# Layer 0's mask added by a matmul for two of four heads, and a new order of normalisations and shifts on GpSimd

## The chip, the cores and the metric

The kernel runs on one core of a Trainium2 chip. The core has five engines that run beside each other: TensorE (PE in the profile; PEld is its loading of the stationary operand), VectorE (DVE), ScalarE (ACT), GpSimd (POOL) and SyncE (SP, which here only starts DMA transfers). Each runs its own instructions strictly in the order in which they were written, and they wait for each other by semaphores. The metric is the time of one execution on the device in microseconds (us), smaller is better.

## The reference

The input x holds 128 graphs of 128 nodes with 256 features, adj says for each graph which nodes are neighbours. Six attention layers follow one another, each with a residual and a layer norm. Cut to what matters:

```python
def layer0(x, adj):                        # 8 heads of 32 features
    q, k, v = [(x @ W + b).reshape(b_, n, 8, 32) for W, b in ...]
    scores = einsum('bnhd,bmhd->bhnm', q, k) / sqrt(32)
    scores = where(adj == 0, -inf, scores)  # one mask for all heads
    h = einsum('bhnm,bmhd->bnhd', softmax(scores), v).reshape(b_, n, 256)
    return layer_norm(h @ Wo + bo + x) * gamma + beta
# layer 1: one head of 256 features, the same form
# layers 2 to 5: one head, q and k of 128 features, x itself times Wc as values
```

All of it is float32.

## The kernel before

**Groups, items, slots.** The graphs go through in 64 groups of two (`G = 2`). Work on a group in one of the layers 1 to 5 is an item; layer 0 of a group is cut into steps. Each engine runs one loop over slots `i`, -12 to 335. A slot holds at most one item (`item(i)`), and five slots in a row hold one item of each of the five layers, of five different groups (`PERIOD = 5`): slots with `i % 5 == 0` start layer 1, 1 layer 5, 2 layer 4, 3 layer 3, 4 layer 2. The steps of layer 0 hang on the same slots: `due(i, lead)` gives the group whose layer 0 is over `lead` slots later. So one new group enters every five slots, and the five slots are what the prediction calls a period.

**Layer 0 within a period.** `score0` (L444) computes the scores of eight heads in the slot of lead 6 (`i % 5 == 4`). A head has 32 features, so PE computes four heads at once in four quarters of its rows: head `quad * 4 + j` uses rows 32j to 32j+31 and writes to PSUM bank `unit_bank[j]`, where the two graphs and two quads of one j lie side by side, 4 times 128 columns. For each j there follow: `row_max0` on VectorE (L773), which adds the mask to the 128 scores of a head, writes the sum to `scores0` in SBUF and finds its minimum (scores are kept negated, so the mask adds +2^100), one fused instruction and one read of its accumulator for each of the four 128-column pieces; `exp0` on ScalarE (L631), four exponentials with their row sums; `reciprocal0` on VectorE; `normalise_probs0` on POOL (L966), two multiplications; `transpose_probs0` on PE (L461), back into `unit_bank[j]`; `move_probs0T` on ScalarE. The four j are spread over slots: score0, row_max0(0) and (1) and exp0(0) in slot 4 of a period, exp0(1), row_max0(2) and (3), exp0(2) and PE's transposes of j = 0 in the next slot, those of j = 1 and 2 in the one after, j = 3 in the next.

**An item.** `transpose_x` (L503) turns x round by four matmuls with the identity into `qk_bank`; it waits for x (POOL's shift, `x_ready`) and for `qk_ready`, ScalarE's having moved the last item's q and k out of that bank (`move_qk`, L661). ScalarE and VectorE split the result into a high and a low half (`split_hi` L652, `split_lo` L806), `project_qk` and `project_v` multiply by weights in three products each, `score`, `row_max`, `softmax`, `transpose_probs`, `context` follow, and in the slot after next `add_residual` (L834) and `statistics` (L856) on VectorE, `find_rstd` (L958) on POOL, `normalise` (L867) on VectorE, `scale` (L977) and `shift` (L985) on POOL, which write x for the next layer, or `x_out` for layer 5. SP stores `x_out`.

**What sets the order.** The order on each engine is written out by hand in its slot loop (PE L560, ScalarE L700, VectorE L888, POOL L993, SP L378). POOL's loop before, for the steps concerned: `normalise_probs0` of j = 0 is due at lead 6, behind `scale` of the item and ahead of its `shift`; the shift of a layer 5 item comes two slots behind its scale (`i - 4`), behind `normalise_probs0` of j = 1. `RESULTS` (L87) lists the order in which POOL's shifts raise `x_ready`, so that PE and SP know what count to wait for.

Of the kernel before, what the change touches and what calls it, by code (L numbers as in the profile page):

```python
# [7 lines left out]
BF16 = mybir.dt.bfloat16  # L8
# [47 lines left out]
LAST = PERIOD * (GROUPS - 1) + STEP * (LAYERS - 2) + 4  # L56
# [30 lines left out]
RESULTS = [n for i in SLOTS for n in ([("item", i - 4)] if item(i - 4) and item(i - 4)[0] == LAYERS - 1 else []) +  # L87
# [33 lines left out]
def gnn_stack(nc: bass.Bass, x_in, xT_in, adj_in, w_in, rows_in, cols_in, eye_in, out):  # L121
# [12 lines left out]
    with ctx:  # L134
# [5 lines left out]
        eye = sb("eye", [P])  # L140
        late_weights = sb("late_weights", [CHUNK])
# [12 lines left out]
        scores0 = sb("scores0", [QUAD, G, QUADS, N])  # L154
# [63 lines left out]
        w0_lo_ready = sem("w0_lo_ready")  # L218
        fused_in_psum = sem("fused_in_psum")
# [118 lines left out]
        def _(sp):  # L338
# [39 lines left out]
            for i in SLOTS:  # L378
                if i == -3:
                    sp.wait_ge(fused_in_psum, 2)  # L380
                    load_chunk(3, later_loaded[1])
                if (group := due(i, 12)) is not None and group + LOADS < GROUPS:
                    sp.wait_ge(x0T_lo_ready, group + 1)
                    load_x0T(group + LOADS)
                if (group := due(i, 8)) is not None and group + LOADS < GROUPS:
                    sp.wait_ge(mask_ready, group + 1)
                    load_adj(group + LOADS)
                if (group := due(i, 2)) is not None and group + LOADS < GROUPS:
                    sp.wait_ge(y_ready, G * (NORM_AT["group", group] + 1))
                    load_x0(group + LOADS)  # L390
                if item(i - 4) and item(i - 4)[0] == LAYERS - 1:
                    store(item(i - 4)[1])
# [4 lines left out]
        def _(pe):  # L397
# [46 lines left out]
            def score0(group):  # L444
# [4 lines left out]
                if group > 0:  # L449
                    pe.wait_ge(headsT_lo_ready, group)  # L450
                    pe.wait_ge(y_ready, G * (NORM_AT["group", group - 1] + 1))
                for g in range(G):
                    for quad in range(QUADS):
                        for j in range(QUAD):
                            r = j * HD
                            mm = pe.matmul(unit_bank[j][:, (g * QUADS + quad) * N:(g * QUADS + quad + 1) * N],
                                           q0T[r:r + HD, quad, g], k0T[r:r + HD, quad, g], start=True, stop=True,
# [3 lines left out]
            def transpose_probs0(group, j):  # L461
                if group == 0 and j == 0:
                    pe.wait_ge(eye_loaded, 16)
# [141 lines left out]
        def _(act):  # L605
# [25 lines left out]
            def exp0(group, j):  # L631
                act.wait_ge(negmax0_ready, after_unit(group, j))
                for g in range(G):
                    for quad in range(QUADS):
                        e = act.activation(probs0[:, j, g, quad], scores0[:, j, g, quad], ACT.Exp, scale=-1.0,  # L635
# [110 lines left out]
        def _(dve):  # L746
# [26 lines left out]
            def row_max0(group, j):  # L773
                dve.wait_ge(scores0_in_psum, group + 1)
                dve.wait_ge(mask_ready, group + 1)
                for g in range(G):
                    for quad in range(QUADS):
                        at = (g * QUADS + quad) * N
                        m = dve.tensor_tensor_reduce(scores0[:, j, g, quad], unit_bank[j][:, at:at + N],  # L779
                                                     mask[:, group % HELD, g], 1.0, LARGEST, ALU.add, ALU.min,  # L780
                                                     negmax0[:, j, g, quad:quad + 1])
                m.then_inc(negmax0_ready, 1)
# [100 lines left out]
            for n, name in enumerate(FIRST_WEIGHTS):  # L883
                dve.wait_ge(w0_hi_ready, n + 1)
                split_weight(first_weight(name).start, KD * D,
                             staged(0)[:, first_weight(name)]).then_inc(w0_lo_ready, 1)

# [50 lines left out]
        def _(pool):  # L938
# [54 lines left out]
            for i in SLOTS:  # L993
                if (group := due(i, 4)) is not None:
                    normalise_probs0(group, 2)
# [10 lines left out]

                if item(i - 4) and item(i - 4)[0] == LAYERS - 1:
                    shift(("item", i - 4))
# [5 lines left out]
                if (group := due(i, 6)) is not None:  # L1014
                    normalise_probs0(group, 0)
# [49 lines left out]
```

## Time and profile before

| | us |
|---|---|
| median of 3 runs | 2372.79 |
| lowest, highest | 2372.15, 2373.63 |
| the profiled execution | 2373.63 |
| its span, first to last instruction | 2371.7 |

| engine | busy us | share of the span |
|---|---|---|
| PE | 2256.2 | 95% |
| PE loading weights | 2133.2 | 90% |
| POOL | 1837.9 | 77% |
| VectorE | 1763.8 | 74% |
| ScalarE | 1618.6 | 68% |

The granted clock of TensorE is 0.988 of full speed over the span. DMA moves 29 GB/s on average. Busy is the time in which at least one instruction of the engine runs; of matmuls, which overlap, it is their union. Since the kernel repeats the same five slots some 60 times, the timeline of one repetition tells more than any sum over the span: the rows below are mostly from one such repetition in the middle.

### The profile page before, as it was taken

The page shows a single profiled execution, that of the slowest core. Times are in us where ns is not written, and L with a number is a line of the kernel's source. Part 1 is how long each engine was busy: PE and PEld are TensorE (multiplying, and loading weights), DVE is VectorE, ACT ScalarE, POOL GpSimd, SP SyncE. Part 2 cuts the span into 40 slices and gives each one's busy share as a digit, 9 for nine tenths or more (in the row PEclk, how much of TensorE's full clock was granted, in tenths as well). Part 3 has the DMA queues.
Part 4 walks back from the last instruction along what each step waited for, and adds up shares of the span by engine and source line. Part 5 has one row for each costly group of instructions (what it writes and reads, how often), then busy time and mean ns, then how long its engine had stood idle before and what let it go on. Part 6 is the DMA issues. An engine that isn't in the chain of part 4 may idle for free.

```text
span 2371.7 us, 59559 instructions
## 1 busy us (share of the span) xinstructions
PE 2256.2 (95%) x20624; PEld 2133.2 (90%) x20624; DVE 1763.8 (74%) x7696; ACT 1618.6 (68%) x5515; POOL 1837.9 (77%) x2437
## 2 busy tenths in 40 slices
PE   6799999999999999999999999999999999999985
PEld 6799999999999999999999999999999999999874
DVE  4677877877777777877877877777777777777763
ACT  5667767767767767767767766766766776776742
POOL 3578878878878878878878878878878878878863
PEclk8999999999999999999999999999999999999997
DMA  4000000100100100000010000000010010010000
GB/s 150 23 24 24 31 28 24 31 28 24 30 28 24 30 28 26 28 28 26 27 28 28 26 28 28 26 28 28 26 28 28 26 28 28 26 29 19 13 10 14
DMA packets 38747, 68.77 MB, mean 29 GB/s; under 512 B 4400, under 2 KB 12848, under 8 KB 37936
## 3 DMA queue, kind: packets, MB, share of 16 engines
q1 hardware_dynamic: 38448, 64.97, 8.9%
q8 instruction: 165, 2.70, 0.5%
q14 instruction: 134, 1.10, 0.2%
HBM read 48.18 MB, written 16.78 MB: 27 GB/s over the span
## 4 chain that ended last, share of the span: by engine, by line
PE 80%; DVE 8%; ACT 7%; POOL 2%; issue 2%; DMA 0%; POOLq 0%; SPq 0%; DVEq 0%
PE value_bank L411 17%; PE qk_bank L403 16%; PE context_bank L556 9%; PE unit_bank L411 8%; PE unit_bank L403 7%; PE qk_bank L510 7%; PE score_bank L540 5%; ACT probs L635 5%; PE unit_bank L467 5%; PE unit_bank L479 3%; DVE scores L779 2%; PE score_bank L537 2%; PE score_bank L547 2%; DVE xT_lo L813 2%; DVE scores L819 1%
## 5 line engine op out<-in xcount | busy, mean ns | idle before, releaser
L982 POOL TENSOR_TENSOR x<-y,rows 128x512 f32<-128x512 f32 x320 | 410.9, 1284 | 200.2 <-DVE y L872 200.1
L872 DVE TENSOR_SCALAR y<-y,mv,rstd 128x256 f32<-128x256 f32 x768 | 320.5, 459 | 212.3 <-POOL rstd L964 211.8
L657 ACT CAST xT_hi<-qk_bank 128x512 fp32r<-128x512 f32 x320 | 187.4, 586 | 403.5 <-PE qk_bank L510 403.5
L635 ACT ACTIVATE probs<-scores,negmax 128x128 f32<-128x128 f32 x1024 | 399.3, 394 | 86.6 <-DVE negmax L779 86.6
L988 POOL TENSOR_TENSOR x<-x,rows 128x512 f32<-128x512 f32 x320 | 412.8, 1290 | 20.4
L403 PE MATMUL qk_bank<-xT_hi,w_lo 128*128 128x256 f32 x1280 | 411.1, 321 | 14.7 <-DVE xT_lo L813 14.5
L411 PE MATMUL value_bank<-w_lo,xT_hi 128*128 128x256 f32 x1280 | 393.3, 307 | 0.0
L403 PE MATMUL qk_bank<-xT_lo,w_hi 128*128 128x256 f32 x1280 | 362.8, 283 | 0.0
L411 PE MATMUL value_bank<-w_hi,xT_lo 128*128 128x256 f32 x1280 | 361.8, 283 | 0.0
L403 PE MATMUL qk_bank<-xT_hi,w_hi 128*128 128x256 f32 x1280 | 361.3, 282 | 0.0
L411 PE MATMUL value_bank<-w_hi,xT_hi 128*128 128x256 f32 x1280 | 360.4, 282 | 0.0
L853 DVE SCALAR_TENSOR_TENSOR y<-context_bank,rtotal,x 128x256 f32<-128x256 f32 x640 | 279.1, 478 | 95.2 <-PE context_bank L556 95.2
L969 POOL TENSOR_TENSOR probs<-probs,rtotal 128x256 f32<-128x256 f32 x512 | 306.4, 620 | 41.8 <-DVE rtotal L798 41.7
L556 PE MATMUL context_bank<-v,probsT 128*128 128x256 f32 x1280 | 335.0, 384 | 1.4 <-ACT probsT L686 1.4
L403 PEld LDWEIGHTS qk_bank<-xT_hi,w_lo 128*128 128x128 f32 x1280 | 243.3, 190 | 60.1 <-DVE xT_lo L813 53.1
L964 POOL TENSOR_TENSOR rstd<-var_eps,minus_half 128x2 f32<-128x2 f32 x384 | 271.9, 708 | 31.9
L819 DVE CUSTOM_DVE_ANT_0 scores<-score_bank,mask 128x128 f32<-128x128 f32 x640 | 160.7, 289 | 181.1 <-PE score_bank L540 159.7
L861 DVE BATCH_NORM_STATS2 bn<-y 128x6 f32<-128x256 f32 x768 | 285.0, 413 | 0.0
L680 ACT ACTIVATE probs<-scores,negmax 128x128 f32<-128x128 f32 x640 | 253.8, 402 | 29.5 <-DVE negmax L819 29.5
L510 PE MATMUL qk_bank<-eye,x 128*128 128x128 f32 x1280 | 199.8, 279 | 64.4 <-ACT kT L669 47.3
L403 PEld LDWEIGHTS qk_bank<-xT_hi,w_hi 128*128 128x128 f32 x1280 | 244.0, 191 | 4.5
L411 PEld LDWEIGHTS value_bank<-w_hi,xT_hi 128*128 128x128 f32 x1280 | 244.2, 191 | 0.0
(90 smaller groups left out, 6480.1 us busy)
## 6 DMA issues: line engine op xcount, KB each, us to landing
x0T<-xT_in SPq DMA_DIRECT2D x64, 256.0 KB, 3.0
x<-x_in SPq DMA_DIRECT2D x64, 256.0 KB, 3.0
out<-x_out SPq DMA_DIRECT2D x64, 256.0 KB, 2.3
adj<-adj_in SPq DMA_DIRECT2D x64, 128.0 KB, 2.2
late_weights<-w_in SPq DMA_DIRECT2D x2, 1024.0 KB, 7.1
rows<-rows_in SPq DMA_DIRECT2D x1, 1792.0 KB, 11.9
probs0T<-w_in SPq DMA_DIRECT2D x4, 256.0 KB, 4.3
x<-w_in SPq DMA_DIRECT2D x1, 1024.0 KB, 13.2
```

The costliest lines, as they stand in the source:

```text
L403: mm = pe.matmul(psum[:, n * G * N:(n + 1) * G * N], split(w, name, kd, at, at + P), flat(xT_half[:, kd]), start=kd == 0 and w is w_lo, st ...
L411: mm = pe.matmul(psum[:, g * D:(g + 1) * D], xT_half[:, kd, g], split(w, name, kd), start=kd == 0 and w is w_lo, stop=kd == KD - 1 and xT_ ...
L510: t = pe.transpose(qk_bank[:, (kd * G + g) * N:(kd * G + g + 1) * N], x[:, group % HELD, g, kd * P:(kd + 1) * P], eye[:, :])
L556: mm = pe.matmul(context_bank[:, g * D:(g + 1) * D], probsT[:, ring(i), g], v[:, ring(i), g], start=True, stop=True)
L635: e = act.activation(probs0[:, j, g, quad], scores0[:, j, g, quad], ACT.Exp, scale=-1.0, bias=negmax0[:, j, g, quad:quad + 1], accum_out=t ...
L853: dve.scalar_tensor_tensor(y[:, r, g], psum[:, g * D:(g + 1) * D], factor[:, g:g + 1], kept[:, g], ALU.mult, ALU.add).then_inc(y_ready, 1)
L861: last = note(dve.bn_stats(bn[:, r, g], y[:, r, g]))
L872: m = dve.tensor_scalar(y[:, r, g], y[:, r, g], mv[:, r, g, 0:1], rstd[:, r, g:g + 1], ALU.subtract, ALU.mult)
L964: pool.tensor_tensor(rstd[:, r], var_eps[:, r], minus_half[:, :], ALU.pow).then_inc(rstd_ready, 1)
L969: m = pool.tensor_tensor(probs0[:, j, g], probs0[:, j, g], rtotal0[:, j, g].unsqueeze(2).to_broadcast([P, QUADS, N]), ALU.mult)
L982: pool.tensor_tensor(result(norm), y[:, NORM_AT[norm] % YS], row_of_each(f"gamma{layer}"), ALU.mult).then_inc(zg_ready, 1)
L988: pool.tensor_tensor(result(norm), result(norm), row_of_each(f"beta{layer}"), ALU.add).then_inc(x_ready, 1)
```

## The change

**Mask.** For j = 0 and j = 2, `score0` first runs one matmul of 512 columns each: the identity in bf16 (`eye16`, a new tile that VectorE casts once at the start) as the stationary operand, the bf16 mask, repeated for the two quads, as the moving one. It fills `unit_bank[j]` with the mask, and the scores of these heads accumulate onto it. `row_max0` of these j is then one reduction over the bank, four minima of 128 columns, and `exp0` of these j reads the bank in PSUM instead of `scores0`, which is half as large. j = 1 and 3 stay as they were. PE now waits for `mask_ready` and `eye16_ready`, VectorE no longer for the mask.

**Order on POOL.** `normalise_probs0` of j = 0 moves to the head of the next slot. The shift of a layer 5 item moves one slot forward, to the place ahead of the other shift. SP's stores and `RESULTS` follow, and the loop has one slot less.

```diff
-LAST = PERIOD * (GROUPS - 1) + STEP * (LAYERS - 2) + 4
+LAST = PERIOD * (GROUPS - 1) + STEP * (LAYERS - 2) + 3
...
-RESULTS = [n for i in SLOTS for n in ([("item", i - 4)] if item(i - 4) and item(i - 4)[0] == LAYERS - 1 else []) +
+RESULTS = [n for i in SLOTS for n in ([("item", i - 3)] if item(i - 3) and item(i - 3)[0] == LAYERS - 1 else []) +
...
+        eye16 = sb("eye16", [P], BF16)
...
-        scores0 = sb("scores0", [QUAD, G, QUADS, N])
+        scores0 = sb("scores0", [QUAD // 2, G, QUADS, N])
...
-                if item(i - 4) and item(i - 4)[0] == LAYERS - 1:
-                    store(item(i - 4)[1])
+                if item(i - 3) and item(i - 3)[0] == LAYERS - 1:
+                    store(item(i - 3)[1])
...
+                else:
+                    pe.wait_ge(eye16_ready, 1)
+
+                pe.wait_ge(mask_ready, group + 1)
+                for j in range(0, QUAD, 2):
+                    pe.matmul(unit_bank[j][:, :], eye16[:, :],
+                              mask[:, group % HELD].unsqueeze(2).to_broadcast([P, G, QUADS, N]),
+                              start=True, stop=False)
...
-                                           q0T[r:r + HD, quad, g], k0T[r:r + HD, quad, g], start=True, stop=True,
+                                           q0T[r:r + HD, quad, g], k0T[r:r + HD, quad, g], start=j % 2 == 1,
+                                           stop=j % 2 == 1 or g == G - 1 and quad == QUADS - 1,
...
-                        e = act.activation(probs0[:, j, g, quad], scores0[:, j, g, quad], ACT.Exp, scale=-1.0,
+                        at = (g * QUADS + quad) * N
+                        masked = scores0[:, j // 2, g, quad] if j % 2 else unit_bank[j][:, at:at + N]
+                        e = act.activation(probs0[:, j, g, quad], masked, ACT.Exp, scale=-1.0,
...
-                dve.wait_ge(mask_ready, group + 1)
...
+                dve.tensor_reduce(negmax0[:, j].rearrange("p g q -> p (g q)"),
+                                  unit_bank[j][:, :].rearrange("p (t n) -> p t n", n=N),
+                                  mybir.AxisListType.X, ALU.min).then_inc(negmax0_ready, 1)
...
+            dve.wait_ge(eye_loaded, 16)
+            dve.tensor_copy(eye16[:, :], eye[:, :]).then_inc(eye16_ready, 1)
...
             for i in SLOTS:
+                if (group := due(i, 5)) is not None:
+                    normalise_probs0(group, 0)
                 if (group := due(i, 4)) is not None:
                     normalise_probs0(group, 2)
...
-
-                if item(i - 4) and item(i - 4)[0] == LAYERS - 1:
-                    shift(("item", i - 4))
                 if item(i - 1):
                     keep_valid(i - 1)
                 if item(i - 2):
                     scale(("item", i - 2))
 
-                if (group := due(i, 6)) is not None:
-                    normalise_probs0(group, 0)
+                if item(i - 3) and item(i - 3)[0] == LAYERS - 1:
+                    shift(("item", i - 3))
```

The order of POOL's instructions before, from the rtotal of slot 4 to the scale of the next slot in a period in the middle (the two normalisations are of j = 0, then of j = 1):

```order
L955 TENSOR_TENSOR rtotal<-rtotal,valid 128x2 [waits rtotal_ready]
L982 TENSOR_TENSOR x<-y,rows 128x512 [waits z_ready]
L969 TENSOR_TENSOR probs0<-probs0,rtotal0 128x256 [waits rtotal0_ready]
L969 TENSOR_TENSOR probs0<-probs0,rtotal0 128x256
L988 TENSOR_TENSOR x<-x,rows 128x512 [waits zg_ready]
L962 TENSOR_SCALAR var_eps<-mv 128x2 [waits stats_ready]
L964 TENSOR_TENSOR rstd<-var_eps,minus_half 128x2 [waits var_eps_ready]
L969 TENSOR_TENSOR probs0<-probs0,rtotal0 128x256 [waits rtotal0_ready]
L969 TENSOR_TENSOR probs0<-probs0,rtotal0 128x256
L988 TENSOR_TENSOR x_out<-x_out,rows 128x512 [waits zg_ready]
L955 TENSOR_TENSOR rtotal<-rtotal,valid 128x2 [waits rtotal_ready]
L982 TENSOR_TENSOR x<-y,rows 128x512 [waits z_ready]
```

The same stretch of POOL in the changed kernel, whose line numbers are 18 higher here:

```order
L973 TENSOR_TENSOR rtotal<-rtotal,valid 128x2 [waits rtotal_ready]
L1000 TENSOR_TENSOR x<-y,rows 128x512 [waits z_ready]
L1006 TENSOR_TENSOR x_out<-x_out,rows 128x512 [waits zg_ready]
L1006 TENSOR_TENSOR x<-x,rows 128x512 [waits zg_ready]
L987 TENSOR_TENSOR probs0<-probs0,rtotal0 128x256 [waits rtotal0_ready]
L987 TENSOR_TENSOR probs0<-probs0,rtotal0 128x256
L980 TENSOR_SCALAR var_eps<-mv 128x2 [waits stats_ready]
L982 TENSOR_TENSOR rstd<-var_eps,minus_half 128x2 [waits var_eps_ready]
L987 TENSOR_TENSOR probs0<-probs0,rtotal0 128x256 [waits rtotal0_ready]
L987 TENSOR_TENSOR probs0<-probs0,rtotal0 128x256
L973 TENSOR_TENSOR rtotal<-rtotal,valid 128x2 [waits rtotal_ready]
L1000 TENSOR_TENSOR x<-y,rows 128x512 [waits z_ready]
```

The shift of x_out, which stood behind both normalisations, now stands ahead of both, and that of x ahead of the one of j = 0.

PE's instructions at the start of `score0` before:

```order
L540 MATMUL score_bank<-kT,qT 128x128 [waits probsT_ready,qk_ready]
L540 MATMUL score_bank<-kT,qT 128x128
L456 MATMUL unit_bank0<-k0T,q0T 128x128 [waits headsT_lo_ready,k0_ready,y_ready,q0_ready,v0_ready]
L456 MATMUL unit_bank1<-k0T,q0T 128x128
L456 MATMUL unit_bank2<-k0T,q0T 128x128
L456 MATMUL unit_bank3<-k0T,q0T 128x128
```

And in the changed kernel:

```order
L550 MATMUL score_bank<-kT,qT 128x128 [waits probsT_ready,qk_ready]
L550 MATMUL score_bank<-kT,qT 128x128
L460 MATMUL unit_bank0<-mask,eye16 128x512 [waits headsT_lo_ready,y_ready,k0_ready,mask_ready,q0_ready,v0_ready]
L460 MATMUL unit_bank2<-mask,eye16 128x512
L467 MATMUL unit_bank0<-k0T,q0T 128x128
L467 MATMUL unit_bank1<-k0T,q0T 128x128
L467 MATMUL unit_bank2<-k0T,q0T 128x128
L467 MATMUL unit_bank3<-k0T,q0T 128x128
```

Two matmuls of 512 columns stand ahead of the 16 of 128; behind them PE's row is the same.

## Rows read from the trace of the kernel before

**Rows 1.** timeline of PE, one period: start us, us, instruction, [idle before]

```profile
1199.92 1.17 PE L456 MATMUL unit_bank<-k0T,q0T 32*128 32x128 f32 x32
1201.02 1.13 PE L556 MATMUL context_bank<-v,probsT 128*128 128x256 f32 x4
...
1203.29 0.28 PE L403 MATMUL qk_bank<-xT_lo,w_hi 128*128 128x256 f32 x1
...
1204.21 0.28 PE L411 MATMUL value_bank<-w_hi,xT_lo 128*128 128x256 f32 x1
1205.21 0.63 PE L510 MATMUL qk_bank<-eye,x 128*128 128x128 f32 x4 [0.72 <-ACT kT L669]
...
1210.90 0.60 PE L467 MATMUL unit_bank<-eye,probs 128*128 128x128 f32 x4
...
1212.67 0.60 PE L467 MATMUL unit_bank<-eye,probs 128*128 128x128 f32 x4
```

**Rows 2.** one period: length; busy PE, PEld, DVE, ACT, POOL; clock; DMA, GB/s

```profile
1199.92:1235.38 35.46, 34.74 (x324) 33.01 (x323) 27.37 (x121) 25.11 (x87) 28.69 (x38) 1.00 0.10 27
```

**Rows 3.** chain that ended last, same period: start us, us, what

```profile
1201.74 0.28 DVE scores L779
...
1202.70 1.15 ACT probs L635 x5
...
1204.35 0.35 ACT qT L667
1204.71 0.37 ACT kT L669
...
1213.27 0.87 PE context_bank L556 x4
...
1222.34 1.41 PE qk_bank L403 x12
```

**Rows 4.** timeline of POOL, the same period

```profile
1201.90 1.30 POOL L982 TENSOR_TENSOR x<-y,rows 128x512 f32<-128x512 f32 x1 [0.85 <-DVE y L872]
1203.28 1.30 POOL L988 TENSOR_TENSOR x<-x,rows 128x512 f32<-128x512 f32 x1
1204.54 0.22 POOL L962 TENSOR_SCALAR var_eps<-mv 128x2 f32<-128x2 f32 x1
...
1206.41 1.29 POOL L982 TENSOR_TENSOR x<-y,rows 128x512 f32<-128x512 f32 x1 [0.69 <-DVE y L872]
1207.84 1.19 POOL L969 TENSOR_TENSOR probs<-probs,rtotal 128x256 f32<-128x256 f32 x2
1208.98 1.29 POOL L988 TENSOR_TENSOR x<-x,rows 128x512 f32<-128x512 f32 x1
1210.33 0.22 POOL L962 TENSOR_SCALAR var_eps<-mv 128x2 f32<-128x2 f32 x1
...
1211.31 1.23 POOL L969 TENSOR_TENSOR probs<-probs,rtotal 128x256 f32<-128x256 f32 x2
1212.50 1.32 POOL L988 TENSOR_TENSOR x_out<-x_out,rows 128x512 f32<-128x512 f32 x1
```

**Rows 5.** waits of the whole span: us in total, times, longest

```profile
PE unit_bank L467 <- POOL probs L969: 8.6, 8, 3.7
```

**Rows 6.** timeline in the run-up: one handover, POOL to PE

```profile
112.75 1.23 POOL L969 TENSOR_TENSOR probs<-probs,rtotal 128x256 f32<-128x256 f32 x2
...
114.04 0.66 PE L467 MATMUL unit_bank<-eye,probs 128*128 128x128 f32 x4 [0.20 <-POOL probs L969]
```

**Rows 7.** timeline of DVE and POOL near the period's end

```profile
1230.14 0.88 DVE L853 SCALAR_TENSOR_TENSOR y<-context_bank,rtotal,x 128x256 f32<-128x256 f32 x2 [0.39 <-PE context_bank L556]
...
1231.98 0.22 POOL L962 TENSOR_SCALAR var_eps<-mv 128x2 f32<-128x2 f32 x1 [1.08 <-DVE mv L864]
```

**Rows 8.** timeline of DVE behind the context matmuls

```profile
1204.03 0.30 DVE L864 BATCH_NORM_AGGREGATE mv<-bn 128x2 f32<-128x6 f32 x2
```

**Rows 9.** groups by line: xcount | busy us, mean ns | idle before

```profile
L764 DVE TENSOR_TENSOR v<-unit_bank,rows 128x512 f32<-128x512 f32 x64 | 44.2, 691 | 51.6 <-PE unit_bank L411 51.6
```

More of the change, by code:

```diff
@@ L218, in gnn_stack @@
         w0_lo_ready = sem("w0_lo_ready")
+        eye16_ready = sem("eye16_ready")
         fused_in_psum = sem("fused_in_psum")
@@ L461, in transpose_probs0 @@
             def transpose_probs0(group, j):
-                if group == 0 and j == 0:
-                    pe.wait_ge(eye_loaded, 16)
                 pe.wait_ge(probs0_ready, after_unit(group, j))
@@ L774, in row_max0 @@
                 dve.wait_ge(scores0_in_psum, group + 1)
-                dve.wait_ge(mask_ready, group + 1)
[L776 to L782, printed above, removed]
+                if j % 2:
+                    for g in range(G):
+                        for quad in range(QUADS):
+                            at = (g * QUADS + quad) * N
+                            m = dve.tensor_tensor_reduce(scores0[:, j // 2, g, quad], unit_bank[j][:, at:at + N],
+                                                         mask[:, group % HELD, g], 1.0, LARGEST, ALU.add, ALU.min,
+                                                         negmax0[:, j, g, quad:quad + 1])
+                    m.then_inc(negmax0_ready, 1)
+                    return
+                dve.tensor_reduce(negmax0[:, j].rearrange("p g q -> p (g q)"),
+                                  unit_bank[j][:, :].rearrange("p (t n) -> p t n", n=N),
+                                  mybir.AxisListType.X, ALU.min).then_inc(negmax0_ready, 1)
             def split_headsT(group):
```

## The prediction

> **What bounds the kernel now.** I read the page first. By it TensorE (PE) is the busiest engine and makes up most of the chain that ended last, so the reader should look at what fills and stops PE. The kernel is a pipeline over 64 groups; one group costs one period of five slots, and the same pattern repeats from the fourth group to the last. A period is the distance between two starts of the first layer's scores: from 1199.92 [rows 1] to the next at 1235.38, so 35.46 us, and in it PE is busy 34.74 us at full granted clock [rows 2]. A change of 0.1 us in a period is about 6 us in the whole. So the question is not how much work each engine saves, but what it does to PE's row within a period.
>
> The reader should then look at PE's row of that one period. It has one gap of size: the transposes of x at 1205.21 had idled 0.72 us, and the profile names ScalarE's kT [rows 1]. The chain of waits says what led to it: VectorE's row_max0 of j = 0 from 1201.74, ScalarE's exp0 from 1202.70, then kT, over at 1205.08 [rows 3]. So row_max0(0) and exp0(0) are on the path, and the change shortens exactly that. The other input of the same transposes, x from GpSimd (POOL), was over at 1203.28 + 1.30 = 1204.58 [rows 4].
>
> The second place is later and shows no gap. POOL normalises the probabilities of j = 0 (norm0) at 1207.84 and of j = 1 (norm1) at 1211.31 [rows 4]; PE transposes them at 1210.90 and 1212.67 [rows 1]. For j = 0 that is 1210.90 - 1209.03 = 1.87 us of slack, but for j = 1 only 1212.67 - 1212.54 = 0.13 us. From the fourth group on nothing waits there, so the waits table holds just 8 waits of PE for POOL's probs, all in the run-up [rows 5]; one of them shows the handover: POOL over at 112.75 + 1.23 = 113.98, PE off at 114.04, so 0.06 us [rows 6]. The real slack of j = 1 is 0.07 us. Between 1206.41 and 1212.54 POOL stands still for next to nothing [rows 4]: whatever is put into this stretch comes out at PE.
>
> **Where POOL's timing comes from.** It has to be asked whether POOL could simply start earlier. At the end of the period before, VectorE's residual waited 0.39 us for PE's context, then POOL 1.08 us for VectorE's statistics [rows 7]; after that the two hand over to one another (POOL idle 0.85 us for y at 1201.90, and POOL's var_eps at 1204.54 follows straight on the shift at 1203.28), down to the scale at 1206.41 [rows 4]. That chain starts at a point of PE's own row, and PE works without a gap from there to the score0 of the next period. So the scale stands 6.49 us behind the start of score0, whatever the length of the period. No edited instruction lies in that chain.
>
> **The change, part by part.**
>
> *Mask by TensorE.* Two matmuls of 512 bf16 columns ahead of score0. No such form is in the trace. The nearest rows are the one-pass matmuls of 256 columns in fp32r: 12 in 1.41 us, 118 ns each, so 236 ns for 512 columns and 0.47 us for two; the dearest are the fp32 passes of context, 4 in 0.87 us, 217 ns for 256 columns [rows 3]: 434 ns for 512, 0.87 us for two if a matmul is one such pass, 1.74 us if it is two. I take 0.47, since one pass over two-byte data is nearer to the one-pass rows. It delays all that PE does behind it up to the gap at 1205: context, project_qk, the value projection. The last matmul of the latter starts at 1204.21 + 0.47 = 1204.68 [rows 1], with the next due 0.12 us behind it, still before the transposes can start, so the gap hides it. Context was over at 1201.02 + 1.13 = 1202.15 [rows 1], now near 1202.62; VectorE, held by row_max0 until 1202.6 [rows 3], took it up only then, and its statistics were over at 1204.33 [rows 8], now about 1204.4, while POOL asks for them at 1204.54. Hidden too, up to about 0.6 us for the pair; beyond that it adds one for one to POOL's chain.
>
> *VectorE.* For j = 0 and 2, four fused max instructions (from 1201.74 to exp0's start at 1202.70, with 0.04 us of handover, 0.92 us) [rows 3] become one reduction of 512 elements from PSUM. Nearest row: 128x512 out of PSUM, 691 ns [rows 9]; a form with one input less can be some 50 ns cheaper, and if it were slow it would cost at most what it replaces. I take 0.65, so 0.27 us less, twice a group. The first is on the path to the gap at 1205; the second is not, since VectorE then waits for POOL's rstd anyway.
>
> *ScalarE.* exp0 of j = 0 and 2 reads PSUM instead of SBUF: 0.41 us a piece in the chain (1202.70 to 1204.35 holds four with their read-outs) [rows 3]. Between nothing and 50 ns less each; I take nothing. With negmax 0.27 us earlier, exp0(0) ends near 1204.08, project_qk is in PSUM at 1203.29 + 0.28 + 0.47 = 1204.04 [rows 1], and and with 0.73 us for the two moves (1204.35 to 1205.08) [rows 3] kT is ready at 1204.8. PE's transposes start near 1204.93 instead of 1205.21: 0.28 us gained, with 0.47 us of new work absorbed.
>
> *POOL's order.* normalise_probs0 of j = 0 leaves the slot of the scale at 1206.41 and opens the next one; the shift of layer 5's result (x_out) comes from 1212.50, behind both normalisations, to the place right after that scale. So before norm0 there are now two shifts instead of none, and before norm1 one instruction of 1.3 us more than before. In POOL's own rows: scale 1206.41; x_out shift 1.29 later at 1207.70 (1.25 to 1.37 by the scale at 1201.90 and its shift at 1203.28); x shift 1.26 later (as 1203.28 to 1204.54) at 1208.96; norm0 1.26 later at 1210.22, over at 1211.41; var_eps 1.14 later at 1211.36; norm1 0.98 behind that (1210.33 to 1211.31) at 1212.34, over at 1213.57 [rows 4]. With 0.06 us of handover PE can transpose j = 0 at 1211.47, not at 1210.90 - 0.28 = 1210.62, and j = 1 at 1213.63. On its own it would be there 1.77 us after j = 0 [rows 1], at 1213.24. Two new gaps, 0.85 and 0.39 us.
>
> *Moved with no price.* Storing layer 5 one slot earlier, one slot less at the end and the cast of the identity at the start: POOL had nothing between the last scale and its shift, and the cast is one short VectorE instruction. Below 1 us together.
>
> **The sum.** From the transposes of j = 1 on, PE's row is as before up to the next score0. They stand 1213.63 - 1212.67 = 0.96 us later than now, and so is every period longer by 0.96 us: the 0.47 of the masks, less 0.75 of the gap at 1205, plus 1.24 of the new gaps. It bites from the fourth group on, where POOL already decides [rows 6], so in 61 groups: 58.6 us. The profiled execution took 2373.63 us: 2432.2. The median of the runs is 0.84 us below it: 2431.4. With the ends of POOL's pitches (0.85 to 1.15 us a period) 2425 to 2443.
>
> **Rivals.**
>
> *A, PE's work alone (2401 us).* If POOL's pace were no limit and the gap at 1205 could not be used, the time would go by the engine with most work: 64 x 0.47 = 30 us less some 2 us, 2401. For it: PE busy 34.74 of 35.46 us [rows 2]. Against it: the gap in rows 1. The Trainium skill, "Perfetto Trace Analysis", section on identifying the most-contended engine, says that the engine with the highest occupancy is the one to improve first; by that rule the added matmuls are the whole price and POOL, at 28.69 of 35.46 us [rows 2], is of no account. What the rows show is a POOL with time to spare over a period and none between 1206.41 and 1212.54.
>
> *B, not slower (2356 us).* The two normalisations are ready in time after all, and only the 0.28 us at 1205 is left: 61 x 0.28 = 17 us less. It decides if POOL's stretch from scale to norm1 shrinks by more than 1.1 us against my sum, for instance if it starts that much earlier. For it: POOL is idle a fifth of each period. Against it: that idle time lies ahead of the stretch, in waits for VectorE and PE that the change does not touch.
>
> *C, dear mask matmuls (2445 to 2495 us).* At 0.87 us for the pair, 0.25 us beyond what is hidden moves POOL's chain as well: 0.96 + 0.25, 61 times, 2446. At 1.74 us: 1.1 us more, about 2498. Against it: no multi-pass fp32 operand in them.
>
> **Numbers.** Forecast 2431: 0.75. A 0.07, B 0.08, C 0.07, something else 0.03. The range 2410 to 2450 holds the forecast's own 2425 to 2443, POOL pitches somewhat off, and C's cheaper end; it leaves out A, B and C's dear end. What this kernel's measurement can tell from no change is about 0.2%, 5 us. Slower: forecast, A, C and half of the rest, 0.90. Faster: B and a little, 0.08. Same 0.02.
>
> **What would show it.** In the trace after: the period near 36.4 us; the gap before the transposes of x at 1205 down from 0.72 to 0.1 or 0.2 us; PE waiting for POOL's probs some 120 times instead of 8, about 70 us in all, around 0.8 us for j = 0 and 0.4 us for j = 1; the mask matmuls at 0.2 to 0.25 us each; the reduction near 0.65 us; VectorE's busy time some 30 us or more lower with nothing to show for it. I am wrong if PE does not wait for POOL there (A or B, told apart by the gap at 1205), or if POOL's scale stands later than 6.5 us behind the start of the scores (C).

## The result

The changed kernel takes 2412.64 us (median of 4 runs, 2412.24 to 2414.25) against 2373.21 us for the kernel before, timed beside it (2372.15 to 2374.24): a ratio of 1.0168, 95% interval 1.0154 to 1.0180. It is 1.7% slower. The forecast was 2431 us, with 2410 to 2450 as its range; the measured time lies in the range, 19 us below the forecast.

Two lines of the changed kernel's page, busy time by engine and the shares of the chain that ended last, and the second of them for the kernel before:

```profile
PE 2298.2 (95%) x20752; PEld 2146.4 (89%) x20752; DVE 1696.3 (70%) x6801; ACT 1619.0 (67%) x5515; POOL 1837.5 (76%) x2437
...
PE 60%; POOL 28%; DVE 8%; issue 2%; ACT 1%; DMA 0%; POOLq 0%; SPq 0%; DVEq 0%
```

```profile
PE 80%; DVE 8%; ACT 7%; POOL 2%; issue 2%; DMA 0%; POOLq 0%; SPq 0%; DVEq 0%
```

VectorE has 67 us less to do than before (1763.8), and PE is busy 42 us more. The line that tells the story is the chain: POOL now makes up 28% of it, where it had 2% before the change. Its waits (us in total, times, longest), the line that answers to [rows 5]:

```profile
PE unit_bank L477 <- POOL probs L987: 47.8, 125, 3.8
```

The 8 waits of PE for POOL's normalised probabilities have become 125, and they recur in every period. PE's row of one period (start us, length us, instruction, [idle before it]), which answers to [rows 1]:

```profile
1217.27 0.61 PE L550 MATMUL score_bank<-kT,qT 128*128 128x128 f32 x4
1217.71 0.59 PE L460 MATMUL unit_bank<-mask,eye 128*128 128x512 bf16 x2
1218.24 1.17 PE L467 MATMUL unit_bank<-k0T,q0T 32*128 32x128 f32 x32
1219.34 1.13 PE L566 MATMUL context_bank<-v,probsT 128*128 128x256 f32 x4
...
1222.91 0.63 PE L520 MATMUL qk_bank<-eye,x 128*128 128x128 f32 x4
...
1229.25 0.66 PE L477 MATMUL unit_bank<-eye,probs 128*128 128x128 f32 x4 [0.49 <-POOL probs L987]
...
1231.43 0.66 PE L477 MATMUL unit_bank<-eye,probs 128*128 128x128 f32 x4 [0.19 <-POOL probs L987]
```

The period starts at the masks, 1217.71. The transposes of x come 5.20 us behind that, where they came 5.29 us behind the start of score0 before (1205.21 - 1199.92); the gap ahead of them in [rows 1] is gone, although 0.5 us of mask matmuls were put in. But the transposes of j = 0 and j = 1 now wait for POOL (0.49 and 0.19 us idle), and those of j = 1 stand 1231.43 - 1217.71 = 13.72 us behind the start, instead of 1212.67 - 1199.92 = 12.75. POOL's row over the same stretch shows why; it answers to [rows 4]:

```profile
1224.28 1.28 POOL L1000 TENSOR_TENSOR x<-y,rows 128x512 f32<-128x512 f32 x1 [0.69 <-DVE y L888]
1225.52 1.29 POOL L1006 TENSOR_TENSOR x_out<-x_out,rows 128x512 f32<-128x512 f32 x1
1226.76 1.29 POOL L1006 TENSOR_TENSOR x<-x,rows 128x512 f32<-128x512 f32 x1
1228.01 1.19 POOL L987 TENSOR_TENSOR probs<-probs,rtotal 128x256 f32<-128x256 f32 x2
1229.16 0.22 POOL L980 TENSOR_SCALAR var_eps<-mv 128x2 f32<-128x2 f32 x1
1229.46 0.71 POOL L982 TENSOR_TENSOR rstd<-var_eps,minus_half 128x2 f32<-128x2 f32 x1
1230.14 1.23 POOL L987 TENSOR_TENSOR probs<-probs,rtotal 128x256 f32<-128x256 f32 x2
```

The scale is 6.57 us behind the start (6.49 before). From there the two shifts, norm0, var_eps, rstd and norm1 follow each other with no pause of more than 0.1 us until 1231.37, and PE's transposes of j = 1 start 0.06 us after that. From the start of the scale to that of norm1 it is 1230.14 - 1224.28 = 5.86 us, where it was 1211.31 - 1206.41 = 4.90 [rows 4]: the shift added 1.24 us from start to start, and short pauses that POOL had there before gave 0.28 us of it back. The chain of waits (start us, us, what) has no PE in this stretch until norm1 is over:

```profile
1224.28 1.28 POOL x L1000
...
1230.17 1.21 POOL probs L987 x2
...
1231.43 0.66 PE unit_bank L477 x4
```

**Where the 41 us between the two profiled executions went.** Both traces were cut at the scores of the sixth group and of the last one (PE's rows, first of before, then of after):

```profile
170.39 0.84 PE L456 MATMUL unit_bank<-k0T,q0T 32*128 32x128 f32 x20
...
2228.50 1.17 PE L456 MATMUL unit_bank<-k0T,q0T 32*128 32x128 f32 x31
```

```profile
166.03 0.73 PE L467 MATMUL unit_bank<-k0T,q0T 32*128 32x128 f32 x16
...
2270.75 0.84 PE L467 MATMUL unit_bank<-k0T,q0T 32*128 32x128 f32 x20
```

Between them lie 58 periods: (2228.50 - 170.39) / 58 = 35.49 us before, (2270.75 - 166.03) / 58 = 36.29 us after. So a period has grown by 0.80 us, 46.6 us in all. The stretch ahead of them is 4.4 us shorter after, the stretch behind them about 1 us. 46.6 - 4.4 - 1.0 = 41.2 us, the difference of the spans. The 4.4 us are not won by the change: the fifth experiment's trace of the kernel before starts its sixth group at 165.39 us, 0.6 us ahead of the changed kernel. Against that trace (span 2366.4 us) the change costs 46.5 us, 2.0%.

### The profile page after: what moved, and what is told of

It reads as the page before. It is cut to its first block, busy times and chain, and to the rows that moved or that the text cites. A ratio compares the mean times of both kernels' runs of the same rounds, so it can differ in the third digit from the quotient of the medians.

```text
span 2412.9 us, 58726 instructions
## 1 busy us (share of the span) xinstructions
PE 2298.2 (95%) x20752; PEld 2146.4 (89%) x20752; DVE 1696.3 (70%) x6801; ACT 1619.0 (67%) x5515; POOL 1837.5 (76%) x2437
## 4 chain that ended last, share of the span: by engine, by line
PE 60%; POOL 28%; DVE 8%; issue 2%; ACT 1%; DMA 0%; POOLq 0%; SPq 0%; DVEq 0%
PE qk_bank L406 12%; PE value_bank L414 12%; PE unit_bank L406 7%; PE unit_bank L414 7%; POOL x L1000 7%; POOL x L1006 7%; PE context_bank L566 7%; POOL probs L987 6%; PE qk_bank L520 4%; POOL rstd L982 4%; DVE y L888 4%; PE unit_bank L477 4%; PE score_bank L550 4%; POOL x_out L1006 3%; PE unit_bank L489 3%; DVE xT_lo L829 2%
## 5 line engine op out<-in xcount | busy, mean ns | idle before, releaser
L692 ACT ACTIVATE probs<-scores,negmax 128x128 f32<-128x128 f32 x640 | 254.0, 402 | 38.6 <-DVE negmax L835 38.4
L406 PEld LDWEIGHTS qk_bank<-xT_lo,w_hi 128*128 128x128 f32 x1280 | 243.2, 190 | 0.0
L414 PEld LDWEIGHTS value_bank<-w_lo,xT_hi 128*128 128x128 f32 x1280 | 243.0, 190 | 0.0
```

The costliest lines, as they stand in the source:

```text
L406: mm = pe.matmul(psum[:, n * G * N:(n + 1) * G * N], split(w, name, kd, at, at + P), flat(xT_half[:, kd]), start=kd == 0 and w is w_lo, st ...
L414: mm = pe.matmul(psum[:, g * D:(g + 1) * D], xT_half[:, kd, g], split(w, name, kd), start=kd == 0 and w is w_lo, stop=kd == KD - 1 and xT_ ...
L692: e = act.activation(probs[:, ring(i), g], scores[:, ring(i), g], ACT.Exp, scale=-1.0, bias=negmax[:, small(i), g:g + 1], accum_out=total[ ...
```

## The experiments

All medians are of the kernel named, beside runs of the kernel before on the same chip: 2373.19 us (7 runs) for the first four, 2369.66 us (13 runs) for the others. Periods are always the mean of the 58 between the sixth group's scores and the last group's. The theory (P): the period is set by POOL's row from the scale to the normalisation of j = 1. Its rivals: added work on PE costs what it is long (W), or the later normalisation of j = 0 is what hurts (N).

**1. The masks alone.** The changed kernel with the order before on POOL:

```diff
 # against the changed kernel, POOL's loop; stores, RESULTS and LAST as in the kernel before
-                if (group := due(i, 5)) is not None:
-                    normalise_probs0(group, 0)
...
+                if item(i - 4) and item(i - 4)[0] == LAYERS - 1:
+                    shift(("item", i - 4))
                 if item(i - 1):
                     keep_valid(i - 1)
                 if item(i - 2):
                     scale(("item", i - 2))
...
-                if item(i - 3) and item(i - 3)[0] == LAYERS - 1:
-                    shift(("item", i - 3))
+                if (group := due(i, 6)) is not None:
+                    normalise_probs0(group, 0)
```

> The masks by TensorE with the kernel before's order on GpSimd (POOL), its stores included. Theory P, POOL's stretch from the scale to the normalisation of j = 1 sets the period: the stretch is as in the kernel before and the two masks (0.44 us) vanish in the gap ahead of the transposes of x, so the period is 35.48 less 0.05 to 0.2 us, the time 2360 to 2370 us. Rival W, TensorE's added work sets it: 64 times 0.44 us more, 2395 to 2402 us. If the time lost or won outside the steady periods (the changed kernel's fourth group started 4.0 us earlier) comes from the masks, group 4 starts at about 130.5 us here; if from POOL's order, at 134.6.

Measured: 2356.27 us (2354.28 to 2357.17), ratio 0.9927 [0.9913, 0.9942]; period 35.30 us. Half of the change is a gain of 0.7% by the medians, and W is out. The median lies 4 us below the range that P gave. The period is at its edge: 0.19 us less, 11 us or 0.5% in the 58 periods. The rest is outside them, by the two traces 4.6 us ahead of them and 2.0 us behind. Group 4's scores start at 130.35 us, which the expectation would put down to the masks; but in the second experiment, without masks, they start at 129.34 us. Neither edit makes it, as the fifth experiment shows.

**2. The order alone.** The mirror image: the kernel before, with the edits of the changed kernel's POOL loop and the stores, `RESULTS` and `LAST` that go with them, and nothing else.

> POOL's new order alone, the masks as before on VectorE. Theory P: POOL ends the normalisation of j = 1 about 1.0 us later, TensorE waits for it in each period, and the period is 36.2 to 36.3 us as in the changed kernel: 2410 to 2420 us, the upper end if the earlier start of group 4 came from the masks. Rival W: nothing is added on TensorE and POOL has time to spare, so 2370 to 2375 us.

Measured: 2415.78 us (2415.13 to 2418.66), ratio 1.0182 [1.0166, 1.0197]; period 36.28 us. The whole loss is in the order. With the first experiment and the two kernels this gives a square of periods: 35.49 without either edit, 35.30 with the masks, 36.28 with the order, 36.29 with both. The masks' gain of 0.19 us exists only while PE, and not POOL, sets the period. Its PE row shows the gap of the kernel before and the waits of the changed kernel together:

```profile
1253.67 1.17 PE L456 MATMUL unit_bank<-k0T,q0T 32*128 32x128 f32 x32
...
1258.97 0.63 PE L510 MATMUL qk_bank<-eye,x 128*128 128x128 f32 x4 [0.72 <-ACT kT L669]
...
1265.12 0.66 PE L467 MATMUL unit_bank<-eye,probs 128*128 128x128 f32 x4 [0.30 <-POOL probs L969]
...
1267.30 0.66 PE L467 MATMUL unit_bank<-eye,probs 128*128 128x128 f32 x4 [0.19 <-POOL probs L969]
```

The gap ahead of the transposes of x is the old 0.72 us, and the waits for POOL are 0.30 and 0.19 us. The transposes of j = 1 are 13.63 us behind the start, nearly where they are with the masks (13.72). So what the masks let PE win ahead of the transposes of x, it only waits away later.

**3. Only the normalisation of j = 0 moved.** The changed kernel with x_out's shift, and the stores, `RESULTS` and `LAST` that go with it, back in their places, behind norm1:

```diff
                 if (group := due(i, 5)) is not None:
                     normalise_probs0(group, 1)
+
+                if item(i - 4) and item(i - 4)[0] == LAYERS - 1:
+                    shift(("item", i - 4))
                 if item(i - 1):
                     keep_valid(i - 1)
                 if item(i - 2):
                     scale(("item", i - 2))
-
-                if item(i - 3) and item(i - 3)[0] == LAYERS - 1:
-                    shift(("item", i - 3))
```

> The changed kernel with the shift of x_out back in its old place behind the normalisation of j = 1; only the normalisation of j = 0 is moved. Theory P: one instruction of 1.3 us less in the stretch, the normalisation of j = 1 ends as before the change, so the time is that of the masks alone within 3 us, 2360 to 2370. Rival N, the later normalisation of j = 0 is what costs: TensorE's wait of 0.5 us for j = 0 stays, 2390 to 2415 us.

Measured: 2356.47 us (2355.21 to 2357.43), ratio 0.9928 [0.9911, 0.9944]; period 35.27 us. PE's row, the transposes of j = 0 and of j = 1:

```profile
1234.18 0.60 PE L477 MATMUL unit_bank<-eye,probs 128*128 128x128 f32 x4
...
1235.95 0.60 PE L477 MATMUL unit_bank<-eye,probs 128*128 128x128 f32 x4
```

Neither the transposes of j = 0 nor those of j = 1 wait for POOL any more. Norm0's new place is free; N is out. The time is that of the masks alone, as P says, and like it 4 us below P's range.

**4. Only the shift moved.** The changed kernel with norm0 back behind the scale, ahead of the two shifts.

```diff
-                if (group := due(i, 5)) is not None:
-                    normalise_probs0(group, 0)
...
                     scale(("item", i - 2))
 
+                if (group := due(i, 6)) is not None:
+                    normalise_probs0(group, 0)
+
                 if item(i - 3) and item(i - 3)[0] == LAYERS - 1:
                     shift(("item", i - 3))
```

> The changed kernel with the normalisation of j = 0 back behind the scale; only the shift of x_out is moved ahead. Theory P: the same instructions stand ahead of the normalisation of j = 1, so the period is that of the changed kernel, 2409 to 2416 us; the wait for j = 0 is gone and that for j = 1 has grown to 0.8 or more. Rival N: with the wait for j = 0 gone the time falls to 2370 to 2385 us.

Measured: 2419.82 us (2419.72 to 2421.07), ratio 1.0197 [1.0182, 1.0213]; period 36.37 us. PE's and POOL's rows:

```profile
1257.03 1.17 PE L467 MATMUL unit_bank<-k0T,q0T 32*128 32x128 f32 x32
...
1267.39 0.60 PE L477 MATMUL unit_bank<-eye,probs 128*128 128x128 f32 x4
...
1270.24 0.66 PE L477 MATMUL unit_bank<-eye,probs 128*128 128x128 f32 x4 [0.62 <-POOL probs L987]
```

```profile
1264.32 1.19 POOL L987 TENSOR_TENSOR probs<-probs,rtotal 128x256 f32<-128x256 f32 x2
1265.47 1.29 POOL L1006 TENSOR_TENSOR x_out<-x_out,rows 128x512 f32<-128x512 f32 x1
...
1268.95 1.23 POOL L987 TENSOR_TENSOR probs<-probs,rtotal 128x256 f32<-128x256 f32 x2
```

The transposes of j = 0 wait no more, those of j = 1 stand 2.85 us behind them instead of 1.77 [rows 1], so the wait has grown to 1.08 us by starts, though the profile's idle time says 0.62 (the records of matmuls reach beyond their successors' starts). As P says, it doesn't matter which instruction of 1.3 us is put into the stretch, only that one is. The time lies 4 us above P's range, though: 0.08 us a period more than the changed kernel. The transposes of j = 1 stand at nearly the same place (13.21 us behind the scores, 13.19 in the changed kernel). The steady periods come in two lengths, about 36.15 and 36.37 us: 19 of the 58 are short in the changed kernel, here only 4, and that makes 0.06 of the 0.08 us. What decides between the two lengths is open. The stores moved with the shift in experiments 2 to 4 and were not tested apart from it; no wait of PE names them.

**5. The kernel before, once more.**

> The kernel before once more, for a second trace of it. In the trace of before, group 4's scores start at 134.6 us and the granted clock between 25 and 35 us is 0.77; in all four variants so far they start at 129.3 to 130.6 and the clock there is 1.00. Theory C, the run-up's clock differs from one execution to the next: this trace shows a start nearer to 130 us, or yet another one. Rival V, the kernel before is slower there in every execution: 134 to 135 us and a clock under 0.9 again. Periods of 35.48 us either way.

One run, 2368.23 us, period 35.50 us. Two stretches of its run-up, and the same of the first trace of before (length, busy PE, PEld, DVE, ACT, POOL, granted clock, DMA share, GB/s):

```profile
15.00:25.00 10.00, 7.61 (x55) 6.12 (x48) 6.00 (x39) 8.26 (x37) 3.56 (x6) 1.00 0.95 383
25.00:35.00 10.00, 7.30 (x104) 6.27 (x102) 2.88 (x11) 3.88 (x8) 4.63 (x6) 1.00 0.18 55
```

```profile
15.00:25.00 10.00, 7.61 (x63) 6.32 (x64) 5.25 (x37) 7.86 (x35) 3.67 (x7) 0.89 0.96 387
25.00:35.00 10.00, 9.03 (x82) 8.57 (x81) 1.88 (x6) 4.17 (x10) 3.71 (x4) 0.77 0.05 16
```

The same kernel, at a granted clock of 1.00 instead of 0.89 in the first, 1.00 instead of 0.77 in the second (then 0.89 instead of 0.83 from 35 to 65 us, and 0.90 instead of 0.85 from 65 to 100); group 4's scores start at 129.6 us instead of 134.6. So the later start is not of the kernel, and it goes with a lower clock in the run-up; in the eight other traces the clock from 25 to 35 us is 1.00, and group 4 starts between 129.3 and 131.3 us. The clock differs between executions: of the 13 runs of the kernel before beside experiments 5 to 8, 7 lie between 2367.5 and 2369.7, at a mean clock of 0.990 or 0.991, and 5 between 2373.1 and 2374.3, at 0.988. The trace from which I predicted is like the latter (2373.63 us at 0.988). It is not the whole story of the spread: the 7 runs beside the first four experiments all lay between 2372.0 and 2374.2 at 0.989 to 0.991.

**6. Mask matmuls whose result is not used.** The kernel before, with the two matmuls ahead of score0; the scores then overwrite the banks, VectorE adds the mask as before. The output is the full one.

```diff
 # score0; the tile eye16 and its cast as in the changed kernel
+                pe.wait_ge(mask_ready, group + 1)
+                for j in range(0, QUAD, 2):
+                    pe.matmul(unit_bank[j][:, :], eye16[:, :],
+                              mask[:, group % HELD].unsqueeze(2).to_broadcast([P, G, QUADS, N]),
+                              start=True, stop=True)
```

> The kernel before with the two mask matmuls of 512 columns added ahead of the scores, which then overwrite the banks (a plain start instead of an accumulation): TensorE has the new work, VectorE and ScalarE do as before. Theory P: 0.44 us of work vanishes in the gap ahead of the transposes of x, whose end is set by ScalarE: the same time within 4 us, 2369 to 2377 us. Rival W, TensorE's work sets the period: 64 times 0.44 us, 2401 us.

Measured: 2371.95 us (10 runs, 2368.73 to 2374.61), ratio 1.0003 [0.9993, 1.0012]; period 35.50 us. Five of the runs lie between 2368.7 and 2371.2 at a clock of 0.990 or 0.991, five between 2372.7 and 2374.6 at 0.988 or 0.989, like those of the kernel before. The new work is free. Where it went:

```profile
1231.32 0.59 PE L458 MATMUL unit_bank<-mask,eye 128*128 128x512 bf16 x2
...
1236.72 0.63 PE L519 MATMUL qk_bank<-eye,x 128*128 128x128 f32 x4 [0.30 <-ACT kT L678]
```

The wait for ScalarE's kT has shrunk from 0.72 to 0.30 us. The transposes of x are 5.40 us behind the first mask, 0.11 us more than they were behind score0's start; but the first mask starts 0.45 us behind the slot's first instruction, where score0 started 0.54 us behind it, so counted from there they have not moved. So masks on PE cost nothing and win nothing. In experiment 1 the transposes of x are 5.20 us behind the first mask, 0.20 us earlier than here, and the period is 0.20 us shorter: what wins there is what VectorE and ScalarE no longer do. Their two shares were not tested apart.

**7. The transposes of j = 1 placed later.** Experiment 3's kernel, with `transpose_probs0(group, 1)` behind `context(i - 2)` in PE's loop.

> The version with only the normalisation of j = 0 moved, and in it TensorE's transposes of j = 1 placed behind the context matmuls instead of ahead of them. They had 0.07 us to spare behind POOL and now have 0.9. Nothing waits there in that version, so the same time within 4 us, 2353 to 2360 us; if a wait of less than the table shows had held them, up to 5 us less.

Measured: 2355.33 us (2354.43 to 2356.01), ratio 0.9930 [0.9911, 0.9946]; period 35.29 us. No difference from experiment 3: with 0.07 us to spare the normalisation of j = 1 was not holding PE.

**8. One mask instead of two.** Experiment 7's kernel, with only j = 0 masked by PE; `scores0` has three parts again.

```diff
...
-                for j in range(0, QUAD, 2):
+                for j in range(1):
...
-                if j % 2:
+                if j:
```

> The version before this one with only the mask of j = 0 by TensorE; j = 2 is masked on VectorE as in the kernel before. In the variant with only the normalisation moved, ScalarE's q and k now wait for TensorE's projection, so 0.22 us of TensorE's work less a period should come back whole: 60 times 0.2 us, 2342 to 2347 us. Rival: x from POOL or exp0 sets the start of the transposes, and nothing or at most 0.1 us a period is won, 2350 to 2357 us.

Measured: 2351.60 us (2350.66 to 2353.34), ratio 0.9916 [0.9901, 0.9931]; period 35.20 us. It is the fastest, 0.8% below the kernel before, but it lies 5 us above the range expected and in that of the rival: the 0.2 us a period did not come back whole, but only 0.09. PE's row:

```profile
1220.34 0.38 PE L460 MATMUL unit_bank<-mask,eye 128*128 128x512 bf16 x1
1220.65 1.17 PE L467 MATMUL unit_bank<-k0T,q0T 32*128 32x128 f32 x32
...
1225.35 0.63 PE L520 MATMUL qk_bank<-eye,x 128*128 128x128 f32 x4
```

One mask takes 1220.65 - 1220.34 = 0.31 us against 0.53 for two, and the transposes of x are 5.01 us behind the start, against 5.20 with two: 0.2 us are won at this place, as forecast. So the rival's price came true, but not its reason: x is over 0.13 us before ScalarE's kT here (1225.08 and 1225.21), and the transposes of x start where the forecast had them. PE's starts one after another then fall back by 0.03 us at the next projection, as much again at the one behind it and by a few hundredths later on, 0.13 us by the end of the period. What they wait for there is open.

## Why the prediction was right, and where it missed

The direction, the place and the mechanism were right: PE waits for norm0 and norm1, since POOL's row between the scale and norm1 had no slack and got one more instruction. Experiments 2, 3 and 4 show it by taking its parts singly. The size was forecast at 58.6 us and is 39.4 by the medians, and 46.5 against the trace of the kernel before with the higher clock in its run-up. The measured time is in the stated range, but below the 2425 to 2443 us that the sum gave. The steps in turn.

- *Where POOL's timing comes from.* The scale was to stay 6.49 us behind the start of the period and is 6.57 behind it. Right within 0.1; the 0.08 us are of the start, as the first mask begins earlier in its slot than score0 did (below).
- *POOL's order.* Norm1 was to end 13.65 us behind the start (1213.57 - 1199.92) and ends at 13.66; PE was to start the transposes of j = 1 at 13.71 and does at 13.72. This sum of POOL's own pitches came out within its reading error: the x_out shift came 1.24 us after the scale instead of 1.29, and the next two instructions 0.03 us sooner together, which offset the 0.08 us above.
- *The masks.* 0.53 us from the first mask to the scores for a forecast of 0.47; since the first mask starts 0.44 us behind the slot's first instruction (1217.27) and score0 started 0.54 us behind it (at 1199.38), the net addition is 0.43. It is hidden in the gap, as experiment 6 shows alone.
- *VectorE's reduction.* Forecast 0.65 us; the row (busy us, mean ns | idle before) says 0.67. ScalarE's exponentials, for which I took nothing, are 28 ns shorter out of PSUM, and the four with their read-outs take 0.16 us less (1.50 instead of 1.66 us):

```profile
L647 ACT ACTIVATE probs<-scores,negmax 128x128 f32<-128x128 f32 x512 | 199.9, 395 | 0.0
...
L647 ACT ACTIVATE probs<-unit_bank,negmax 128x128 f32<-128x128 f32 x512 | 181.1, 367 | 71.9 <-DVE negmax L796 71.9
...
L796 DVE TENSOR_REDUCE negmax<-unit_bank 128x4 f32<-128x512 f32 x128 | 86.3, 674 | 4.5 <-PE unit_bank L467 4.5
```

- *The gap at 1205.* I had the transposes of x start 5.01 us behind the start; it is 5.20. ScalarE's row:

```profile
1220.35 0.37 ACT L647 ACTIVATE probs<-unit_bank,negmax 128x128 f32<-128x128 f32 x1 [1.01 <-DVE negmax L796]
...
1221.92 0.47 ACT L679 ACTIVATE qT<-qk_bank,cols 128x256 f32<-128x256 f32 x1
1222.29 0.47 ACT L681 ACTIVATE kT<-qk_bank,cols 128x256 f32<-128x256 f32 x1
```

Exp0 was to end 4.16 us behind the start and does at 4.14, but by luck: it begins at 2.64 and not at 2.51, and is 0.16 us shorter. What was mis-sized are the two moves: I took 0.73 us for them and they last 0.84 (1221.92 to 1222.76), since the chain's row counts qT only from the end of what stood before it. They also begin 0.05 us later than I had them, 0.04 us behind PE's projection. In the changed kernel that costs nothing, since the time is waited out later; for experiment 1 it decides the gain.
- *The sum: "from the transposes of j = 1 on, PE's row is as before".* This is the step that failed, by 0.16 us a period, 9 us in all. The period grew by 0.80 us and not by 0.96. The larger part is a wait of the kernel before that I had left out, since it names no idle PE: the projection behind the context waited for xT_lo. PE's rows of before and after in the same place, and the waits of its weight loads in the whole span (us in total, times, longest), before and after:

```profile
1213.10 1.03 PE L556 MATMUL context_bank<-v,probsT 128*128 128x256 f32 x4
1214.04 0.39 PE L403 MATMUL qk_bank<-xT_hi,w_lo 128*128 128x256 f32 x1
1214.26 0.28 PE L403 MATMUL qk_bank<-xT_hi,w_hi 128*128 128x256 f32 x1
```

```profile
1231.92 1.03 PE L566 MATMUL context_bank<-v,probsT 128*128 128x256 f32 x4
1232.60 0.47 PE L406 MATMUL qk_bank<-xT_hi,w_lo 128*128 128x256 f32 x1
1232.90 0.28 PE L406 MATMUL qk_bank<-xT_hi,w_hi 128*128 128x256 f32 x1
```

```profile
PEld qk_bank L403 <- DVE xT_lo L813: 53.1, 138, 3.1
...
PEld qk_bank L406 <- DVE xT_lo L829: 32.3, 77, 1.8
```

Weight loading had been idle for 0.31 us ahead of the load at 1214.04 and was not ahead of that at 1232.59; over the span 61 such waits are gone, about one in each period. From the context's start to the projection's second matmul it was 1.16 us and is 0.98: being later, PE finds VectorE just done (xT_lo is over at 1232.54). (The first matmul's record starts 0.26 us sooner, but it is longer by 0.08.) So a delay at one point was paid for in part by a wait behind it, 0.17 us in the mean of the 58 periods. The other terms are small: 0.10 us is in my count, as the period's start moved by that much within its slot and the transposes of j = 1 are 0.97 us later behind it, but only 0.87 behind the slot's first instruction; against it, the context follows the transposes 0.06 us later than before, and another 0.06 us is lost in small steps over the rest of the period. (The periods come in two lengths, 39 near 36.36 us and 19 near 36.15; I have not found why.)
- *The 61 groups.* By the traces the first of the steady periods is the sixth group's, so 58 would have been right: 3 us.
- *The base.* The profiled execution of before lost 5.0 us in a run-up at a lower clock, which that of the changed kernel did not; no step of the sum allows for that. Without it the account closes: from the forecast 58.6 us, 9.3 go for the period (58 times 0.16) and 2.9 for the three groups, which leaves 46.4, against 46.5 between the changed kernel's span and that of the fifth experiment. Between the two spans that the forecast stood on it is 41.2, and 39.4 between the medians.

The rivals: A (PE's work) is out by experiments 1 and 6, and C (dear masks) by the row of L460. Rival B is out for the change by the measured time and the 125 waits. That experiment 1, with half of the change, measured its 2356 us is chance: its period is 0.19 us shorter instead of 0.28, and the rest lies outside the periods. What I expected to see and did not: waits for POOL of 70 us in all. They came 125 times, as forecast, but sum up to 47.8 us, since the profile's idle time counts from the modelled end of the last matmul; by starts they are 0.65 and 0.41 us for forecasts of 0.85 and 0.39. The Trainium skill's rule from "Perfetto Trace Analysis", section on identifying the most-contended engine, sends the reader to PE here in either kernel (95% busy in both, and 90% and 89% in loading weights, by which it wants TensorE judged). By this case's runs that points to the right row in the kernel before, in which the gap of 0.72 us lies, though more work for PE cost nothing there (experiment 6). It misleads for the change: POOL, at 28.69 of 36.36 us busy in a period (28.69 of 35.46 before), cost 43 us by the order of its work alone (experiment 2).

## What to carry to other kernels

In a kernel that repeats one pattern, look on each engine for the stretch without idle time that ends at a consumer with little slack, and measure that slack by starts and handovers: here it was 0.07 us on an engine with a fifth of its time idle, and one instruction of 1.3 us moved into the stretch cost 0.8 us in each of 58 periods (the rest of it went into short pauses, the slack and a later wait). Test the parts of a change singly: this one is a gain of 0.7% and a loss of 1.8% by the medians, and the gain is invisible while the loss is there. When a delay is added, ask also which later waits it makes superfluous, among them those that have no idle entry on the engine itself.

## What the runs showed of the hardware

- A matmul of 512 bf16 columns with a full identity as the stationary operand adds 0.22 us between PE's starts (two in 0.53 us with the change to the scores, one in 0.31), and a group of accumulating fp32 matmuls of 32 rows each on top of it runs at the pace of plain ones (1.10 us for the 32 in both kernels).
- Exponentials of 128 columns took 367 ns out of PSUM and 395 ns out of SBUF.
- The granted clock in the first 100 us differs between executions of the same kernel: 0.77 or 1.00 of full speed, so partly at the lower or wholly at the higher of the two levels (1.2 and 2.4 GHz), in the stretch from 25 to 35 us. In the ten us ahead of it PE was busy 7.61 us in both, and the clock there was 0.89 in the one and 1.00 in the other. Group 4 starts 5 us later with the lower one. From 100 to 2300 us it was 1.00 in each stretch that was read; at the end, where PE has less to do, it falls again (0.84 from 2300 to 2350 us in the kernel before, with PE busy 30.32 of the 50 us).
